# Order of the setup work on VectorE and GpSimd ahead of the first q product

**Profiler page.** The page is one execution under the profiler, slowest core; times in us unless marked ns, Lnnn a source line. Parts: engine busy times, 40 slices in busy tenths (PEclk is TensorE's granted clock), DMA queues, the critical chain, the costliest instruction groups (busy, mean ns, idle before and its releaser), DMA issues.

```text
span 860.0 us, 20938 instructions
## 1 busy us (share of the span) xinstructions
PE 778.3 (90%) x6517; PEld 641.2 (75%) x6526; DVE 587.4 (68%) x1591; ACT 485.1 (56%) x1068; POOL 291.3 (34%) x316
## 2 busy tenths in 40 slices
PE   2689999999999998765999999999999999999991
PEld 1347777777777776553887888888888888888880
DVE  7468898988989888895787544455555555555553
ACT  1255758484848576522466555565656565655562
POOL 3010000101010100053265555555555555555542
PEclk9989999999999999897999999999999999999996
DMA  4104253444445333502244644646364646464734
GB/s 190 49 25 178 63 190 92 161 106 146 112 153 129 143 120 115 147 1 57 57 75 63 96 79 76 125 75 148 68 146 71 146 69 147 73 143 72 141 46 97
DMA packets 102691, 90.08 MB, mean 105 GB/s; under 512 B 63761, under 2 KB 94225, under 8 KB 101457
## 3 DMA queue, kind: packets, MB, share of 16 engines
q1 hardware_dynamic: 87648, 68.45, 27.8%
q0 software_dynamic: 14976, 20.78, 16.1%
HBM read 48.70 MB, written 27.39 MB: 88 GB/s over the span
## 4 chain that ended last, share of the span: by engine, by line
PE 72%; DVE 15%; ACT 5%; issue 4%; DMA 2%; POOL 1%; ACTq 0%; SPq 0%; another core or an unknown queue 0%; DVEq 0%; POOLq 0%
PE ps L909 40%; PE ps L924 18%; PE ps L980 5%; PE ps L1012 3%; DVE wgu L1272 3%; PE ps L974 2%; ACT wgu L771 2%; DVE hf L1212 2%; DVE wdn L1272 1%; DVE st L1384 1%; PE ps L950 1%; DVE wdn L1517 1%; DVE st L1192 1%; PE ps L983 1%; DVE hT L1222 1%
## 5 line engine op out<-in xcount | busy, mean ns | idle before, releaser
L909 PE MATMUL ps<-xhl,wgu 128*128 128x256 f16 x3102 | 386.2, 274 | 13.0 <-DMA xhl<-attw 6.6
L909 PEld LDWEIGHTS ps<-xhl,wgu 128*128 (+1 forms) x3102 | 302.8, 98 | 57.5 <-issue 10.3
L1212 DVE SCALAR_TENSOR_TENSOR hf<-ps,sc,silu 128x256 f32<-128x256 f32 x330 | 159.5, 483 | 187.9 <-ACT silu L723 142.6
L924 PE MATMUL ps<-wdn,hT 128*128 (+1 forms) x1870 | 253.7, 274 | 11.3 <-DVE hT L1222 8.9
L723 ACT ACTIVATE silu<-ps,sc 128x256 f32<-128x256 f32 x275 | 130.4, 474 | 234.3 <-PE ps L909 213.0
L924 PEld LDWEIGHTS ps<-wdn,hT 128*128 128x128 f16 x1870 | 182.5, 98 | 37.1 <-DVE hT L1222 6.3
L672 POOL DMA_INDIRECT acc_d<-ysb,gst x78 | 129.5, 1660 | 44.6 <-POOL gst L668 30.9
L605 POOL TENSOR_TENSOR rstd<-ve,mhalf 128x4 f32<-128x4 f32 (+1 forms) x32 | 30.7, 960 | 301.8 <-DVE ve L1197 280.2
L1222 DVE TENSOR_TENSOR hT<-hf,hT 128x256 f16<-128x256 f32 x275 | 114.9, 418 | 1.7
L737 ACT CAST hT<-hf 128x256 f16<-128x256 f32 x275 | 109.8, 399 | 9.5 <-DVE hf L1212 7.8
L661 POOL DMA_INDIRECT attw<-xn_d,gst x78 | 79.9, 1025 | 44.5 <-POOL gst L657 32.6
(11 more groups left out here) (239 smaller groups left out, 758.0 us busy)
## 6 DMA issues: line engine op xcount, KB each, us to landing
wgu<-in_gu SPq DMA_DIRECT2D x8, 1408.0 KB, 6.2
att<-in_x SPq DMA_DIRECT2D x16, 512.0 KB, 5.1
wdn<-in_dn SPq DMA_DIRECT2D x8, 768.0 KB, 8.1
x_d<-att SPq DMA_DIRECT2D x8, 512.0 KB, 2.9
xn_d<-wgu SPq DMA_DIRECT2D x8, 512.0 KB, 3.4
acc_d<-ysb SPq DMA_DIRECT2D x16, 256.0 KB, 3.1
att<-x_d SPq DMA_DIRECT2D x8, 512.0 KB
att<-acc_d SPq DMA_DIRECT2D x7, 512.0 KB
```

What stands on the lines that cost most here:

```text
L909: ins = te.matmul(o, slot_gu(slot, hw, k, j), x(hx, k), start=(n == 0), stop=(n == len(TERMS) - 1))
L924: ins = te.matmul(y_bank(u, tt), h(hh), slot_dn(slot, c, hw), start=(c == 0 and n == 0 and tt == 0), stop=(c == FC - 1 and n == 1 and tt = ...
L1212: v.scalar_tensor_tensor(out=hf[lo:P, c % 2 * TW:(c % 2 + 1) * TW], in0=up, scalar=scale_of(slot, 1, lo, P), in1=silu[lo:P, c % 2 * TW:(c ...
```

**Timings so far.**

| | before |
|---|---|
| runs, median (lowest to highest) | 859.06 us (858.79 to 860.45) |
| the profiled execution, its own time | 861.79 us |
| span of the profiled execution | 860.0 us |
| PE busy | 778.3 us (90%) |
| DVE busy | 587.4 us (68%) |
| ACT busy | 485.1 us (56%) |
| POOL busy | 291.3 us (34%) |
| chain that ended last: PE, DVE, ACT | 72%, 15%, 5% |
| first q product starts | 19.09 us |

**Computes.**

```python
qkv = layernorm(x) @ Wqkv_w.T + Wqkv_b            # per batch: 512 x 768
a   = einsum('bthd,bshd->bhts', q, k)             # 32 heads of 8
ctx = groupnorm(einsum('bhts,bshd->bthd', a, v)) * gn_w + gn_b
x   = x + layernorm(ctx @ out_w.T + out_b)
xf  = layernorm(x)
topw, topi = top_k(softmax(xf @ gate_w.T), 2)      # weights made to sum to 1
ffn = silu(xf @ gw.T) * (xf @ uw.T) @ dw.T         # hidden width 704
x   = x + layernorm(shared_ffn + sum_of_routed_ffn)
```

**Patch.** POOL makes the bias pattern ahead of its first reciprocal root instead of behind it. DVE's `weight_scale` is cut in two: `weight_max` (maxima and diagonals) stays in ln1_stats, and the rest comes behind the normalisation. ACT and DVE make the weight halves of q first, and those of k and v behind turn1_out. `split_bias` moves from ln1_stats to the end of turn1_out, PE's transpose of the bias pieces from ahead of q to the start of the first kv step, and `spread_bias` and the halves of the gate weights to the first `prep_max` of batch 0, which stands behind the first kv_out.

```diff
--- before.py
+++ after.py
@@ -617,9 +617,9 @@
 
             for b, step in PROGRAM:
                 if step[0] == "ln1_stats":
-                    root(LN1, b + 1, NT)
                     if b < 0:
                         make_pick()
+                    root(LN1, b + 1, NT)
                 if step[0] == "ctx_norm":
                     root(GN, b, KD)
                 if step[0] == "lno_stats":
@@ -710,9 +710,9 @@
 
             act.wait_ge(wqkv_staged, 16)
             act.wait_ge(wscale_made, 1)
-            for lo, hi in ((0, D), (D, 3 * D)):
+            def weight_hi(lo, hi):
                 a.activation(wqkvT[:, 0, :, lo:hi], early[:, :, lo:hi], ACT.Copy, scale=colv[:, 12:13]).then_inc(w_hi_made, 1)
-            act.wait_ge(setup_loaded, 16)
+            weight_hi(0, D)
 
             def gate_up(t, c, slot):
 
@@ -789,6 +789,8 @@
                     for k in range(KD):
                         use_done(act, b, TURN1 + k)
                         a.activation(xq[:, 0, k, :], att_bank(TURN1 + k)[:, :], ACT.Copy, scale=X_SCALE).then_inc(xq_hi, 1)
+                    if b < 0:
+                        weight_hi(D, 3 * D)
                 if kind == "q_out":
                     for m in range(KD):
                         use_done(act, b, QU + m)
@@ -958,15 +960,16 @@
                     spread(-1)
                 if kind == "prep_spread":
                     spread(b)
-                if kind == "q" and b < 0:
+                if kind == "kv" and b < 0 and step[1] == 0:
                     pe.wait_ge(bias_split, 1)
                     te.transpose(max_ps[0:3 * NB, 2 * P:3 * P], bias3, ident[:, :]).then_inc(bias_turned, 1)
+                    pe.wait_ge(w_lo_made, 2)
                 if kind == "turn1" and b + 1 in PE_FIRST:
                     turn(b, TURN1, xn, xn_made, b + 2)
                 if kind == "q":
                     x1_ready(pe, b + 1)
                     if isinstance(b, int) and b < 0:
-                        pe.wait_ge(w_lo_made, 2)
+                        pe.wait_ge(w_lo_made, 1)
                         pe.wait_ge(setup_loaded, 16)
                     for m in range(KD):
                         bank_ready(pe, b, QU + m)
@@ -1113,7 +1116,7 @@
             v = nc.vector
             dve.sem_inc(h_made, 2)
             dve.sem_inc(lo_made, 2)
-            def weight_scale():
+            def weight_max():
 
                 dve.wait_ge(wqkv_staged, 16)
                 v.tensor_reduce(mx[:, 0:1], early, AX.XY, ALU.max, apply_absolute_value=True).then_inc(setup_link, 1)
@@ -1123,6 +1126,9 @@
                 dve.wait_ge(setup_link, 2)
                 v.tensor_scalar(diag[:, 0:P], ident[:, :], mx[:, 0:1], None, ALU.mult)
                 v.tensor_scalar(diag[:, P:2 * P], ident[:, :], mx[:, 1:2], None, ALU.mult).then_inc(diag_made, 1)
+
+            def weight_scale():
+
                 dve.wait_ge(max_spread, 1)
                 v.tensor_reduce(mxa[:, 0:2], max_ps[:, 0:2 * P].rearrange("p (a n) -> p a n", a=2), AX.X, ALU.max).then_inc(max_read, 1)
                 dve.wait_ge(max_read, 1)
@@ -1165,17 +1171,17 @@
                 rows = max_ps[0:3 * NB, 2 * P:3 * P].rearrange("p (o m) -> p o m", o=1).to_broadcast([3 * NB, NB, P])
                 v.tensor_tensor(blocks, rows, blocks, ALU.mult).then_inc(bias_made, 1)
 
-            def weight_lo():
-                for n, (lo, hi) in enumerate(((0, D), (D, 3 * D))):
-                    dve.wait_ge(w_hi_made, n + 1)
-                    v.scalar_tensor_tensor(out=wqkvT[:, 1, :, lo:hi], in0=early[:, :, lo:hi], scalar=colv[:, 12:13], in1=wqkvT[:, 0, :, lo:hi],
-                                           op0=ALU.mult, op1=ALU.subtract).then_inc(w_lo_made, 1)
+            def weight_lo(n, lo, hi):
+                dve.wait_ge(w_hi_made, n + 1)
+                v.scalar_tensor_tensor(out=wqkvT[:, 1, :, lo:hi], in0=early[:, :, lo:hi], scalar=colv[:, 12:13], in1=wqkvT[:, 0, :, lo:hi],
+                                       op0=ALU.mult, op1=ALU.subtract).then_inc(w_lo_made, 1)
+
+            def gate_halves():
                 v.tensor_scalar(gate16[:, 0:KD * E], gateT, colv[:, 14:15], None, ALU.mult).then_inc(gate_made, 1)
                 dve.wait_ge(gate_made, 1)
                 v.scalar_tensor_tensor(out=gate16[:, KD * E:], in0=gateT, scalar=colv[:, 14:15], in1=gate16[:, 0:KD * E],
                                        op0=ALU.mult, op1=ALU.subtract).then_inc(gate_made, 1)
                 dve.wait_ge(setup_loaded, 16)
-                dve.wait_ge(const_made, 7)
 
 
             links = [0]
@@ -1344,14 +1350,14 @@
                 if kind == "ln1_stats":
                     dve.wait_ge(x_loaded, 16 * (b + 2))
                     stats(lambda t: xn[:, t, :], b, LN1)
-                    if isinstance(b, int) and b < 0:
-                        weight_scale()
-                        split_bias()
+                    if b < 0:
+                        weight_max()
                 if kind == "ln1_apply":
                     dve.wait_ge(rstd_made[LN1], b + 2)
                     normalise(xn, LN1).then_inc(xn_made, 1)
-                    if isinstance(b, int) and b < 0:
-                        weight_lo()
+                    if b < 0:
+                        weight_scale()
+                        weight_lo(0, 0, D)
                 if kind == "turn1" and b + 1 not in PE_FIRST:
                     dve.wait_ge(rows1_hi, turned_before(b + 1, PE_FIRST)[1] + 1)
                     v.scalar_tensor_tensor(out=rows1[:, :, 1, :], in0=xn, scalar=X_SCALE, in1=rows1[:, :, 0, :], op0=ALU.mult, op1=ALU.subtract).then_inc(rows1_made, 1)
@@ -1361,7 +1367,8 @@
                         v.scalar_tensor_tensor(out=xq[:, 1, k, :], in0=att_bank(TURN1 + k)[:, :], scalar=X_SCALE, in1=xq[:, 0, k, :],
                                                op0=ALU.mult, op1=ALU.subtract).then_inc(xq_lo, 1)
                     if b < 0:
-                        spread_bias()
+                        weight_lo(1, D, 3 * D)
+                        split_bias()
                 if kind == "state_out":
                     use_done(dve, b, STATE)
                     for m in range(KD):
@@ -1371,6 +1378,9 @@
                     route(kind, step[1])
                 if kind == "prep_max":
                     prep_max(b, step[1], stg_gu, stg_dn)
+                    if b == 0 and step[1] == 0:
+                        spread_bias()
+                        gate_halves()
                 if kind == "prep_diag":
                     prep_diag(b)
                 if kind == "prep_scale":
```

**Effect.** Change in run time: -0.28%.

| | before | after |
|---|---|---|
| median of 19 runs (lowest to highest) | 859.83 us (858.79 to 863.44) | 857.24 us (855.91 to 859.89) |
| ratio to before, 95% interval | | 0.9972 [0.9964, 0.9981] |
| the profiled execution, its own time | 861.79 us | 856.20 us |
| span of the profiled execution | 860.0 us | 854.4 us |
| PE, DVE, ACT, POOL busy | 778.3, 587.4, 485.1, 291.3 us | 776.4, 586.5, 485.1, 290.0 us |

The kernel became faster by 0.28%, about 2.4 us (0.0028 x 859.83). No work left the kernel; the busy times are the same within 2 us. The first 16 us can be compared step by step.

What follows compares the result with a forecast made beforehand. DVE was taken to bound the stretch before q, with ACT capping the 3.5 us taken off. 859.06 - 2.6 (earlier q) + 0.4 (bias transpose, 0.42 us) gave about 856.9 us, range 855.7 to 858.7.

Steps and rivals of the forecast that it cites:

- net gain of 2.2 us: Whole kernel: q 2.6 us earlier less 0.4 us, from 859.06 us to about 856.9 us.
- DVE bounds the way to q, and ACT becomes the road: From 6.85 to 19.09 us: DVE is nearly all the chain; afterwards ACT's 1.28 us table load leads, q at about 16.5 us.
- 3.5 us taken off DVE's road, in three blocks: Ahead of q: bias pieces 1.95 us, two thirds of low halves about 1.2 us, gate halves 0.34 us leave DVE's road.
- POOL's part: about 0.7 us: DVE diagonal ahead of q: 0.94 us against its twin's 0.27 us; pattern before root saves some 0.7 us.
- A wait of 0.4 us for the variance step: At 6.68 us, the variance step may wait about 0.4 us for POOL, against the gain.
- The bias transpose costs 0.42 us between q and kv: On PE: the transpose, formerly in a hole, now stands between q and kv and costs back 0.42 us.
- The gain is carried to the end: Later batches hang on this start, so the gain, net 859.06 to about 856.9 us, should carry to the end.
- The way to slower, PE staying slow behind a longer hole ahead of q: After q: some 13 kv products stay slow, 13 x 0.21 = 2.7 us, giving 859.6 us; chance of slower 0.09.

**Why the prediction was right.**

**Main cause.** The kernel is 0.28% faster (ratio 0.9972 [0.9964, 0.9981]) because the first q product starts 2.78 us earlier, at 16.31 instead of 19.09 us. Two parts do it: POOL's pattern made ahead of its first reciprocal root alone moved q by 1.05 us, the new order of DVE, ACT and PE alone by 1.07 us, both together by 2.78 us. Most of the last 0.66 us needs both, since the normalisation, pulled forward, ran into POOL's steps (2.40 us instead of 1.29 us) where the pattern was still behind the root. 0.17 us of it comes from the weight load, which landed later in the profile of the new order alone, so that DVE's weight maximum began at 7.13 instead of 6.96 us; that this belongs to the order is not shown. The forecast of a net gain of 2.2 us (2.6 us of q less 0.4 us) came out near the measured 2.4 us, though several of its terms were mis-sized, in part by errors that cancel.

**DVE bounds the way to q, and ACT becomes the road.** This step held as far as the high third. After the change the chain goes scale, table load (1.28 us on ACT), high third (0.73 us), low third of the weights (0.75 us on DVE), low half of xq (1.21 us on DVE), q. The prediction had ACT carry the road further, through two casts of xq (1.2 us) and then one low half of 0.7 us; these casts ran beside DVE's low third and are not in the chain. That q started at 16.31 us, close to the forecast of about 16.5 us, is partly luck. The terms that the forecast named from the table load on add up to 3.78 us, so it had the load start at about 12.7 us. The load started 0.55 us earlier than that, and what followed it took 2.86 us instead of 2.5 us. The Trainium skill, page "ScalarE: Activation LUTs", section "What ACT_TABLE_LOAD costs", gives about 1283 ns for the load and about 1380 ns more for a drain at every switch to a different set. The trace agrees with the load; the drain is not seen here, where ACT was idle ahead of the load and its first activation begins as the load ends (12.17 + 1.28 us against 13.46 us). Nor is it seen in the kernel before at a load right behind other work: a cast ends at 352.07 us, the load begins at 352.09 us, and the next activation at 353.38 us. The measurement decides: a load costs 1.28 us here.

**3.5 us taken off DVE's road, in three blocks.** The prediction took three blocks of DVE's work off the way to q: the split of the biases (1.95 us), the low halves of the k and v weights (about 1.2 us) and the gate halves (0.34 us). The sum was right as work, but they are not worth the same. The bias split was the largest, and with it put back ahead of q in the changed kernel q started at 16.22 us and the kernel took 857.47 us (ratio 0.9969): DVE has 2.22 us to spare there, under ACT. It is free there because the normalisation now stands ahead of the scale; no run moved the normalisation alone. The halves of k and v, high and low together, were worth 1.45 us of q: with them put back q started at 17.76 us and the kernel took 859.24 us, ratio 0.9986. What the gate halves are worth is not shown, as no run put them back. The prediction came near the total (2.6 us forecast, 2.78 us measured) because it let ACT cap the gain, and did not say which block was the free one.

**POOL's part: about 0.7 us.** The prediction expected this from POOL making its pattern earlier, and the term was mis-sized. It counted the diagonal alone (0.94 us before, 0.29 us after). Alone on the kernel before, the move gave 1.05 us, because the first small step of the scale had also waited (0.62 against 0.17 us); taken out of the changed kernel it cost 1.71 us of q, 0.17 us of them by the later weight load. The sign to read was in the timeline of the kernel before: a DVE step that takes about three times as long as a like one beside it and ends with a POOL step. The diagonal began at 8.76 us and took 0.94 us; the POOL step beside it, and the other pair, are these:

```profile
8.75 0.87 POOL L610 TENSOR_SCALAR_AFFINE_SELECT wgu<-wgu 128x768 f32<-128x768 f32 x1
...
10.68 0.83 POOL L616 CAST attw<-wgu 128x768 bf16<-128x768 f32 x1
10.90 0.62 DVE L1129 TENSOR_SCALAR pw<-mxa 128x2 f32<-128x2 f32 x1
```

The Trainium skill, page "SBUF — State Buffer", section "Who interferes with whom", says that copies, casts and `tensor_scalar` on DVE in a two-port mode and GpSimd exclude each other for a whole instruction, and that on trn2 `tensor_reduce` never contends. The times agree on both, though no run shows the ports: the first diagonal, the first step of the scale and the normalisation (all `tensor_scalar`) stretched beside POOL, and the weight maximum, a `tensor_reduce` of 128x1536, took 1.75 us with POOL at work beside it and 1.73 to 1.74 us for the same shape later, with POOL idle.

**A wait of 0.4 us for the variance step.** The prediction expected DVE's variance step to wait that long for POOL's pattern. At most 0.06 us came of it: the step took 0.17 us in the changed kernel, as before, and 0.21 and 0.23 us in two other profiles with the pattern first, where it started up to 0.06 us earlier; in all three it ended at 6.96 us, just behind POOL's step. The 0.4 us were set against the gain, and so hid part of the POOL term.

**The bias transpose costs 0.42 us between q and kv.** Mis-sized as well: it lies in the chain for 0.11 us where PE's products took 0.22 us by then, and for 0.21 us where they still took 0.43 us. Its own time is longer, 0.27 and 0.42 us, but the next product starts before it is over.

**The gain is carried to the end.** The prediction had later batches hang on this start. The ratio agrees: q is 2.78 us earlier, and the kernel 0.28% faster, about 2.4 us (the interval is 1.6 to 3.1 us). The profiles show it for the first third of the kernel. Between the kernel with POOL's part alone and the changed kernel, q moves by 1.73 us, the first product of the shared expert by 1.60 us (67.09 to 65.49) and a statistics step of a later batch still by 1.60 us (278.33 to 276.73). With the k and v halves put back, q is 1.45 us late, the shared expert 1.54 us (67.03) and the same statistics step 1.54 us (278.27). From 70 to 280 us the granted clock read 1.00 in all three. Behind that it differs (0.91, 0.86 and 0.83 from 360 to 400 us, in the order POOL's part alone, change, halves put back), and the groups of products at the end, 1.53 and 1.39 us apart (837.39 and 837.25 against 835.86), fit a carried gain but do not prove it.

**The way to slower, PE staying slow behind a longer hole ahead of q.** The prediction named as its strongest rival that some 13 products of k and v would stay at 0.43 us each, for 2.7 us. This did not come. The hole grew (PE was idle for 3.63 us ahead of q instead of 1.29 us) and q's products still began at 0.43 us each, but the products of 0.22 us came no later after the start of q than before: the twelve products of q took 4.55 us against 5.29 us, and the first six of k and v 1.29 us in both. (The rates are read from the durations; the record of the granted clock reads 1.00 in these stretches, even where a product takes 0.43 us.) The 0.74 us between 5.29 and 4.55 us cannot be called a gain of the change. With the bias split put back, q starting 0.09 us earlier and the hole 3.56 us long, they took 5.30 us, and the first six of k and v 1.47 us; with POOL's pattern alone on the kernel before they took 4.71 us. What sets the moment at which PE speeds up stays open.

**What to carry to other kernels.**

When setup work is moved off an engine, look for which engine will be the road afterwards, and what fits beneath it: a block that hides under another engine's wait costs nothing where it is, and the smaller one behind it may be the one that pays. Look also at what GpSimd does at the new time of each DVE step (a diagonal of 0.29 us took 0.69 to 0.94 us beside it); an order that is right on one engine gave only 1.07 us here until GpSimd's work was moved too, and 2.78 us with it.

**What was not expected of the hardware.**

A single profile could not have settled this change. The spans in the profiles of the six kernels ran from 854.4 to 860.4 us, and do not follow the start of q: with the bias split put back q started first of all (16.22 us), and the span was 858.6 us. One place where it came in is the first key and value product of the second batch, where PE had been idle for 2.60 to 3.14 us. The profile by stretches, of the kernel before (stretch, its length, PE busy with its instructions, granted clock, DMA share, GB/s):

```profile
55.40:58.40 3.00, 2.74 (x6) 0.50 0.00 0
58.40:61.40 3.00, 2.98 (x14) 1.00 0.52 175
```

and of the kernel after, the same products:

```profile
52.20:53.70 1.50, 1.42 (x7) 1.00 0.00 0
53.70:56.70 3.00, 3.00 (x16) 1.00 0.46 157
```

Six products took 2.74 us at a granted clock of 0.50, the 1.2 GHz level, in the profiles of the kernel before, of the bias split put back and of POOL's pattern put back. They took 1.47 us at 1.00, the 2.4 GHz level, in the other three. The three profiles with the slow products are those with 5.29 to 5.30 us for q, and the three with the longest spans (858.6 to 860.4 us against 854.4 to 856.1 us). Kernels of both orders are in both groups, so this was not the change. Nor was it a longer hole: PE had been idle for 2.60 to 2.62 us ahead of the slow products and for 2.91 to 3.14 us ahead of the fast ones. What puts an execution into one group or the other was not tried. It is why a step of 2 us was judged by the start of q and by ratios from a dozen runs or more.
